# Attention and channel mixing on eight cores: another order of GpSimd's, SyncE's and ScalarE's work in the closing stages

## What was changed

SyncE issues the load of the second batch's third heads tile before the third of four weight chunks, and the fourth before the last of them. ScalarE takes the first relu before the last chunk's high part. GpSimd takes the low parts of the second heads tile after the normalisation of the next unit instead of before it; the reciprocal root of (batch 0, tile 3) before the low part of chunk ("mr", 1) instead of after it; and that of (batch 1, tile 2) after three of the four ("mv") chunks instead of before all of them. `AFTER_STEPS` is ("mr", 2), ("mr", 3), ("mv", 0) to ("mv", 3). No operation is added or left out.

```diff
                     load_x_again()
-            for c in loads[LAST + 2]:
+            last_loads = loads[LAST + 2]
+            for c in last_loads[:2]:
                 load_chunk(c)
             load_heads(1, 2)
+            load_chunk(last_loads[2])
             load_heads(1, 3)
+            for c in last_loads[3:]:
+                load_chunk(c)
...
             heads_hi_part(1, 3)
-            for chunk in AFTER_STEPS[2:]:
+            for chunk in AFTER_STEPS[2:5]:
                 chunk_hi(chunk)
             relu_k(0, 0)
+            chunk_hi(AFTER_STEPS[5])
...
                 if kind == "split" and what[0] in BY_POOL:
+                    if what[0] == ("mr", 1):
+                        ln_rstd(0, TILES - 1, ln_step2, rstd_ready2)
                     chunk_lo(*what)
-                elif kind == "heads" and tuple(what) in HEADS_BY_POOL:
-                    heads_lo_part(*what)
+                elif kind == "heads" and tuple(what) == (0, 0):
+                    heads_lo_part(0, 0)
...
                 for s, i in NORMS_AFTER.get(n, []):
                     normalise(s, i)
-            ln_rstd(0, TILES - 1, ln_step2, rstd_ready2)
+                if (kind, *what) == ("scores", LAST - 1, 2):
+                    heads_lo_part(0, 1)
...
-            for t in (1, 2):
-                ln_rstd(1, t, ln_step2, rstd_ready2)
-            for chunk in AFTER_STEPS[2:]:
+            ln_rstd(1, 1, ln_step2, rstd_ready2)
+            for chunk in AFTER_STEPS[2:5]:
                 chunk_lo(chunk)
+            ln_rstd(1, 2, ln_step2, rstd_ready2)
+            chunk_lo(AFTER_STEPS[5])
             ln_rstd(1, 3, ln_step2, rstd_ready2)
```

## The computation

```python
# x, ctx: (16, 512, 512) f32; 16 heads of 64; band of +-128 keys
def attention(query, ctx):
    q, k, v = heads_of(query @ Wq), heads_of(ctx @ Wk), heads_of(ctx @ Wv)
    scores = einsum('bhqd,bhkd->bhqk', q, k) / sqrt(64)
    scores = where(abs(i - j) > 128, -inf, scores)
    return merge(softmax(scores) @ v) @ Wo

def mixing(x):
    x_prev = concatenate([zeros, x[:, :-1]], axis=1)
    xr = mu_r * x + (1 - mu_r) * x_prev
    xk = mu_k * x + (1 - mu_k) * x_prev
    return sigmoid(xr @ W_r.T) * (square(relu(xk @ W_k.T)) @ W_v.T)

x = x + tanh(g_xattn) * attention(layernorm(x), ctx)
x = x + tanh(g_ffn) * mixing(layernorm(x))
```

## Baseline

| what | value |
| --- | --- |
| time, median of 3 runs | 387.02 us (386.84 to 387.75) |
| profiled execution, slowest core, first to last instruction | 384.8 us |
| TensorE (PE) busy | 370.2 us, 96% |
| VectorE (DVE) busy | 276.7 us, 72% |
| ScalarE (ACT) busy | 234.8 us, 61% |
| GpSimd (POOL) busy | 156.1 us, 41% |
| chain that ended last | PE 69%, DVE 11%, DMA 7%, ACT 5%, POOL 3% |
| DMA | 43.40 MB, mean 113 GB/s |

### One profiled run, no edit

The page is one execution under the profiler, slowest core; times in us unless marked ns, Lnnn a source line. Parts: engine busy times, 40 slices in busy tenths (PEclk is TensorE's granted clock), DMA queues, the critical chain, the costliest instruction groups (busy, mean ns, idle before and its releaser), DMA issues.

```text
span 384.8 us, 6233 instructions; the slowest of 8 cores (382.4 to 384.8 us)
## 1 busy us (share of the span) xinstructions
PE 370.2 (96%) x1974; PEld 314.6 (82%) x1974; DVE 276.7 (72%) x685; ACT 234.8 (61%) x563; POOL 156.1 (41%) x220
## 2 busy tenths in 40 slices
PE   5999999999999999999999999989998999999996
PEld 3677887899888998888888988778876787888885
DVE  4796867977797777565479777858777793769614
ACT  4453567887888886556488878975754352651510
POOL 1342134266535653403243564693727435151000
PEclk9899999999999999999999999999999999999999
DMA  8964532444564476212336439634184200001102
GB/s 172 327 173 115 147 74 61 124 120 141 175 176 123 114 181 165 61 61 71 83 83 176 116 93 235 175 101 121 62 236 129 67 2 27 0 2 55 56 0 109
DMA packets 29423, 43.40 MB, mean 113 GB/s; under 512 B 4176, under 2 KB 10576, under 8 KB 29392
## 3 DMA queue, kind: packets, MB, share of 16 engines
q1 hardware_dynamic: 29392, 43.01, 41.2%
HBM read 20.98 MB, written 5.24 MB: 68 GB/s over the span
## 4 chain that ended last, share of the span: by engine, by line
PE 69%; DVE 11%; DMA 7%; ACT 5%; issue 3%; POOL 3%; SPq 1%; DVEq 0%; ACTq 0%; POOLq 0%
PE job L570 17%; PE job L584 8%; PE out L639 7%; PE score L665 7%; PE tr L616 7%; PE out L665 7%; PE score L602 4%; PE score L605 4%; PE job L657 4%; DMA ring<-mix_wr 3%; PE out L584 2%; DMA first_stage<-wv 2%; DVE pT L965 2%; DVE probs L952 2%; DMA heads_raw<-heads 1%
## 5 line engine op out<-in xcount | busy, mean ns | idle before, releaser
L1149 POOL TENSOR_SCALAR probs<-probs,inv_sums 128x256 f32<-128x256 f32 (+1 forms) x128 | 67.5, 541 | 120.6 <-DVE inv_sums L959 120.6
L798 ACT ACTIVATE probs<-probs,neg_max 128x256 f32<-128x256 f32 (+1 forms) x128 | 70.8, 558 | 19.0 <-DVE neg_max L952 18.7
L965 DVE TENSOR_TENSOR pT<-tr,pT 128x512 fp32r<-128x512 f32 (+1 forms) x96 | 53.1, 594 | 10.4 <-ACT pT L810 9.0
L952 DVE CUSTOM_DVE_ANT_0 probs<-score,band 128x256 f32<-128x256 f32 (+1 forms) x128 | 57.0, 482 | 2.7 <-PE score L605 2.0
L570 PE MATMUL job<-ctxT,wqk 128*128 128x512 f32 x192 | 53.9, 417 | 2.4 <-ACT ctxT L784 1.7
L810 ACT ACTIVATE pT<-tr 128x512 fp32r<-128x512 f32 (+1 forms) x96 | 45.2, 519 | 16.5 <-PE tr L616 16.3
L570 PE MATMUL job<-xT,wqk 128*128 128x512 f32 x180 | 47.2, 399 | 0.0
L616 PE MATMUL tr<-ident,probs 128*128 128x128 f32 x320 | 43.6, 274 | 1.1 <-POOL probs L1149 0.9
L639 PE MATMUL out<-pT,v 128*128 128x256 f32 (+3 forms) x256 | 42.3, 308 | 0.8 <-issue 0.8
L570 PEld LDWEIGHTS job<-ctxT,wqk 128*128 128x128 f32 x192 | 34.5, 193 | 10.1 <-ACT ctxT L784 2.2
L616 PEld LDWEIGHTS tr<-ident,probs 128*128 128x128 f32 x320 | 36.7, 140 | 4.7 <-issue 1.2
(11 more groups left out here) (134 smaller groups left out, 623.0 us busy)
## 6 DMA issues: line engine op xcount, KB each, us to landing
k_twice<-k_hi SPq DMA_DIRECT2D x64, 128.0 KB, 3.1
q_stack<-q_parts SPq DMA_DIRECT2D x64, 128.0 KB, 2.3
heads<-out_sb SPq DMA_DIRECT2D x12, 256.0 KB, 3.4
heads_raw<-heads SPq DMA_DIRECT2D x8, 384.0 KB, 5.5
ring<-wk SPq DMA_DIRECT2D x9, 256.0 KB, 3.4
ring<-wq SPq DMA_DIRECT2D x9, 256.0 KB, 2.9
x<-x SPq DMA_DIRECT2D x8, 256.0 KB, 8.8
ring<-wo SPq DMA_DIRECT2D x8, 256.0 KB, 3.1
```

Of the source, the lines that this page charges most:

```text
L798: act.activation(probs[:, h, score_span(i)], probs[:, h, score_span(i)], ACT.Exp, bias=neg_max[:, c:c + 1], scale=-1.0, accum_out=sums[:, ...
L952: nc.vector.tensor_tensor_reduce(out=probs[:, h, score_span(i)], in0=score_ps[h][:, 0:n], in1=band[:, at_key:at_key + n], scale=-(HEAD ** ...
L965: dve.tensor_tensor(pT[:, h, LO, first:first + n, :], tr_ps[h][:, 0:n * P].rearrange("p (n m) -> p n m", m=P), pT[:, h, HI, first:first + ...
L1149: pool.tensor_scalar(probs[:, h, score_span(i)], probs[:, h, score_span(i)], inv_sums[:, c:c + 1], 1.0, ALU.mult, ALU.mult).then_inc(norme ...
```

## A guess before measuring

The prediction took TensorE to bound the closing stages, so the gain is the sum of its removed waits: 0.5 + 1.6 + 1.0 = 3.1 us, from 387.0 to 383.9 us, range 382.7 to 386.0 us.

## Timing with the edit

The edit hardly moved the run time (-0.41%).

The changed kernel takes 385.73 us as a median, the kernel before 387.46 us beside it; the ratio is 0.9959, with a 95% interval of 0.9948 to 0.9969. By the ratio that is 1.6 us less, about half of what was forecast. The medians, 1.7 us apart, are over all executions; the ratio leaves out the slow ones, two of 21 after (granted clock down to 0.81) and one of 21 before.

What follows compares the result with a forecast made beforehand.

Steps and rivals of the forecast that it cites:

- What holds the place: Closing stages: TensorE bounds them, waiting four times in the last 130 us and never after 325 us, so gains reach the end.
- The normalisation ahead of the heads' low parts: Last step but one: transposes start 0.92 us late behind GpSimd's low parts; normalising first wins 0.5 us.
- The reciprocal root taken earlier and the heads loads: Last normalised tile: its transposes wait 1.6 us; an earlier root and a heads load some 6 us earlier win 1.6 us.
- The relu ahead of the last weight chunk: First gate product: it waits 1.0 us for the first relu on ScalarE; moved ahead, the relu wins 1.0 us.
- The way to slower: Shared load queues: weight load and next chunk 2 us later each, shifts and mixing 4 us late, about 388.5 us.

## Review

### Why the prediction came out half right

The change makes the kernel 0.41% faster (0.9948 to 0.9969 of the time before), 1.6 us, where 3.1 us were forecast: 0.5 us from GpSimd's normalisation taken ahead of the heads' low parts, 1.6 us from an earlier reciprocal root and heads loads, 1.0 us from the relu. The measured gain comes from the relu, which alone made the kernel 0.9 us faster, and in a smaller part from the root and the loads, some 0.6 us alone; the normalisation's new place gives nothing, and one more part, told below, was not run alone. Two terms of the sum failed: the 0.5 us came back in GpSimd's queue, and the 1.6 us stood on one core alone.

- **What holds the place: right in the tail.** The forecast said that TensorE never waits after about 325 us. From the first v product on all cores need 43.83 to 43.84 us before and after, so what is won ahead of it reaches the end. But the waits of one core's trace were taken for the gain of all. And of the four waits that it counted in the last 130 us, one of 0.8 us has no other engine behind it and is still there, while the 0.92 us that it priced first end just ahead of these 130 us.

- **The normalisation ahead of the heads' low parts, counted as 0.5 us of the 0.92 us that TensorE waited: wrong.** The wait went: the stretch from the first output projection to the transposes that had waited shrank from 7.80 to 6.74 us. But the next stretch, to the first transposes of normalised tiles, grew from 32.3 to 33.55 us. With this part alone put back the kernel took 385.99 us, 0.9946 (0.9929 to 0.9963) of the time before, against 385.73 us and 0.9959 with it, no difference clear of noise; from the first output projection to the end it was 131.9 to 132.1 us against 132.1 to 132.2 us. The cause is GpSimd's queue. About 10 us later TensorE needs the low part of the last chunk of Wo, the output projection's weight, which stands in the same queue behind all that was reordered; it ended 14.44 us after the first projection's start before and 14.63 us with the change. A wait on a queue that sets the pace was exchanged for others on the same queue. With one low part of 1.29 us moved from GpSimd to VectorE the second stretch fell from 33.55 to 33.05 us, which bears this out. The forecast looked only at the first reader after the low parts, and allowed 0.4 us for it; it should have followed the queue to its last urgent entry.

- **The reciprocal root taken earlier and the heads loads, counted as 1.6 us: wrong in size.** The 1.6 us, TensorE's wait for the last normalised tile, stood on the profiled core, whose weight load had taken 10.82 us. On the other seven cores of the same execution TensorE waited 0.8 us for the same tile, and 0.7 us remain. The step that failed is that the tile would be ready when TensorE gets to it: the root did run at once, but then VectorE's two normalisations take 2.96 us beside GpSimd's low parts, where one takes 0.54 us alone. With the root and the loads moved and nothing else the kernel took 387.04 us, 0.9985 (0.9973 to 0.9997) of the time before, some 0.6 us; the stretch from the first transposes of normalised tiles to the k product, 20.7 us before on that one core and 19.1 on the others, is then 19.0 us on all. What this part gives besides is that a late load no longer costs extra: in the run with the heads' low parts put back, one core had a weight load of 10.75 us, and its stretch took 18.6 us. That this is what tells in the time of the slowest core, when a load is late, fits the numbers but was not shown by itself.

- **The relu ahead of the last weight chunk, counted as 1.0 us: right.** TensorE waited 0.5 to 1.1 us for it on the eight cores, and with the change 0. With this move alone the kernel took 386.73 us, 0.9977 (0.9963 to 0.9990) of the time before, 0.9 us, by its median the largest single part. The stretch from the first k product to the first r product took 16.97 to 17.77 us before, 16.32 to 16.47 us with this move alone, and 16.32 us on all cores with the whole change.

- **A part that the sum leaves out: a later reciprocal root of the second batch's third tile.** It stands behind three weight chunks of the v product instead of ahead of them, and with it ScalarE began on the last of these chunks at 72.0 to 72.2 us after the first output projection's start, against 74.9 to 77.1 us before, 75.4 to 76.5 us with the relu alone and 74.8 to 75.4 us with the first root and the loads alone. From the k product to the first v product the cores need 29.0 us with the whole change and 29.04 to 29.66 us with the relu alone, so it can be worth up to 0.6 us on a core. It was not run by itself, and its share of the time stays open.

- **The way to slower, an earlier heads load that delays the weight loads and with them all mixing: not seen.** With the root and loads alone no core took longer than 19.04 us from the first transposes of normalised tiles to the k product (19.09 to 20.73 us before), nor longer than 17.25 us from there to the r product (16.97 to 17.77 us before).

The two parts run by themselves, 0.23% and 0.15%, add up to 0.38%, near the measured 0.41%. Their intervals are as wide as the parts, so how the 1.6 us divide between them and the part that was not run is known to some 0.5 us; that the normalisation's part is no gain is seen on all eight cores.

### What to carry to other kernels

Before a wait is counted as a gain, follow the queue of the engine that releases it to the last entry that the bottleneck engine needs soon. Here that entry ended 0.2 us later, the wait came back there, and reordering within the queue won nothing, while taking 1.29 us of work out of it won 0.5 us. Read the waits of all cores before a size is taken from the slowest one: the 1.6 us that one core alone had came with a weight load of 10.82 us in that execution, and the other seven had half of it. The move that paid on every core took an urgent instruction, the relu, out from behind a load: its wait of 0.5 to 1.1 us went, and the stretch in which it stood became more even from core to core.

### What was not expected of the hardware

VectorE's normalisation of a 128x512 tile takes 0.54 us, but nearly three times that while GpSimd makes low parts. Both are seen on core 3 of the kernel before, where GpSimd was idle from 289.81 to 291.63 us (timeline):

```profile
291.04 0.54 DVE L1008 TENSOR_SCALAR xn<-x,mean_var,rstd 128x512 f32<-128x512 f32 x1
...
293.39 2.69 POOL L1130 TENSOR_TENSOR mix_wr<-ring,mix_wr 128x512 fp32r<-128x512 f32 x2
293.46 1.48 DVE L1008 TENSOR_SCALAR xn<-x,mean_var,rstd 128x512 f32<-128x512 f32 x1 [1.89 <-POOL rstd L1142]
```

On core 3 of the changed kernel (`rstd` is the reciprocal root):

```profile
291.47 1.26 POOL L1147 TENSOR_TENSOR rstd<-var_eps,minus_half 128x1 f32<-128x1 f32 x1
...
292.71 4.14 POOL L1135 TENSOR_TENSOR mix_wr<-ring,mix_wr 128x512 fp32r<-128x512 f32 x3
292.74 2.96 DVE L1013 TENSOR_SCALAR xn<-x,mean_var,rstd 128x512 f32<-128x512 f32 x2
...
295.84 0.63 PE L681 MATMUL tr<-ident,xn 128*128 128x128 f32 x4 [0.68 <-ACT xnT L836]
```

Two normalisations in 2.96 us are 1.48 us each, about one GpSimd low part (4.14 / 3 = 1.38 us). The counter-example is core 4 of the kernel with the heads' low parts put back, where a weight came late and GpSimd had nothing to do at first:

```profile
293.04 0.64 ACT L788 ACTIVATE mix_wr<-ring 128x512 fp32r<-128x512 f32 x1 [2.52 <-DMA ring<-mix_wr]
...
293.11 0.99 DVE L1013 TENSOR_SCALAR xn<-x,mean_var,rstd 128x512 f32<-128x512 f32 x2
...
293.75 4.17 POOL L1135 TENSOR_TENSOR mix_wr<-ring,mix_wr 128x512 fp32r<-128x512 f32 x3 [0.65 <-ACT mix_wr L788]
```

There both took 0.99 us, and the stretch from the first transposes of normalised tiles to the k product was 18.60 us against 19.0 us on the others. The next one, to the r product, was 16.65 us against 16.32 us, so together this core lost nothing by its late load. No run took GpSimd's low parts out of the way on purpose, so this rests on the overlap in the traces. The Trainium skill (SBUF — State Buffer, "Who interferes with whom") says that VectorE and GpSimd share a pair of ports, and that an instruction of either that takes it makes the other wait until it is through; the 1.48 us beside low parts of 1.38 us and the 0.54 us alone agree with that.

The row of TensorE above also shows the limit of an inferred releaser. It names ScalarE's copy of the tile before, which ended at 295.80 us, just ahead, but in the program these transposes wait for the copies of the two tiles before that one, and for the tile's own normalisation. That ended at 295.70 (292.74 + 2.96), 0.14 us before TensorE went on.
